# Experts' prelude: the shared experts' gated rows moved between the parts of the second comparison

## The edit

On VectorE, `choose` is cut into three functions, and in the second half the two gated rows of the shared expert (`hidden`, `low_h`) stand between its parts, ahead of `choice_kept(0)`, of the weights' chain and of the splits that follow. `choice_kept(1)` and the split of the second half of the down weights, `low_d(2)`, stand behind `most` and `low_w(SH + 2)`; `low_w(SH + 1)` moves ahead of the product with `total`. On ScalarE the cast `high_w(SH + 1)` comes behind `silu(0, 1)` and `high_d(E // 2, E)` behind `high_h(0, 1)`. On TensorE the waits follow: the first routed `gate_up` waits for one half of the transposed choice, and the second halves of `dsplit` and of `nselT` are waited for later. No operation is added or dropped.

```diff
--- before.py
+++ after.py
@@ -990,18 +990,21 @@
             project(0, 0)
             turned_choice(1)
             project(0, 1)
-            pe.wait_ge(nselT_ready, 2)
+            pe.wait_ge(nselT_ready, 1)
             pe.wait_ge(skip_in, 16)
             pe.wait_ge(wsplit, SH + 1)
             gate_up(0, SH)
             pe.wait_ge(sums_ready, 1)
             pe.matmul(ps_sum, ones[:, :], sums[:, :, :].rearrange("p a e -> p (a e)"), start=True, stop=True)\
                 .then_inc(sums_done, 1)
-            pe.wait_ge(dsplit, 3)
+            pe.wait_ge(dsplit, 2)
             for k in range(SH + 1, NX):
                 pe.wait_ge(wsplit, k + 1)
                 gate_up(0, k)
+                if k == SH + 1 + E // 2:
+                    pe.wait_ge(dsplit, 3)
                 project(0, k - 1)
+            pe.wait_ge(nselT_ready, 2)
             pe.wait_ge(xsplit, B)
             gate_up(1, 0)
             project(0, NX - 1)
@@ -1066,11 +1069,11 @@
             high_d(0, E // 2)
             sigmoid(1)
             silu(0, 0)
-            high_w(SH + 1)
             high_h(0, 0)
             silu(0, 1)
+            high_w(SH + 1)
+            high_h(0, 1)
             high_d(E // 2, E)
-            high_h(0, 1)
             high_w(SH + 2)
             high_w(SH + 3)
             for k in range(SH, NX):
@@ -1170,7 +1173,7 @@
                                              lb[:, :].rearrange("p (o e) -> p o e", o=1).broadcast_to([P, QT, E]), ALU.add)
                 last.then_inc(lg_copied, 1)
 
-            def choose(half):
+            def compare(half):
 
                 dve.wait_ge(score_done, half + 1)
                 ts = slice(8 * half, 8 * half + 8)
@@ -1181,8 +1184,14 @@
                 dve.tensor_tensor(beats[:, ts, :, :], other, own, ALU.is_gt)
                 link(dve.tensor_tensor(ties[:, ts, :, :], other, own, ALU.is_equal))
                 link(dve.tensor_tensor(ties[:, ts, :, :], ties[:, ts, :, :], before, ALU.mult))
+
+            def order_ranks(half):
+                ts = slice(8 * half, 8 * half + 8)
                 link(dve.tensor_tensor(beats[:, ts, :, :], beats[:, ts, :, :], ties[:, ts, :, :], ALU.add))
                 link(dve.tensor_reduce(rank[:, ts, :], beats[:, ts, :, :], AX_X, ALU.add))
+
+            def choose(half):
+                ts = slice(8 * half, 8 * half + 8)
                 if half == 0:
                     dve.wait_ge(xT_done, 2 * B)
                 dve.tensor_scalar(nsel[:, ts, 0:E], rank[:, ts, :], 1.5, None, ALU.is_gt).then_inc(nsel_ready, 1)
@@ -1198,31 +1207,33 @@
             dve.wait_ge(small_in, 16)
             logit_half(0)
             low_w(1)
+            compare(0)
+            order_ranks(0)
             choose(0)
             low_d(0, E, NX)
             logit_half(1)
+            compare(1)
+            hidden(0, 0)
+            order_ranks(1)
+            low_h(0, 0)
             choose(1)
+            hidden(0, 1)
             choice_kept(0)
+            low_h(0, 1)
+            low_w(SH)
             chosen = both[:, 1, :, :].rearrange("p e t -> p t e")
             weight = both[:, 0, :, :].rearrange("p e t -> p t e")
             link(dve.tensor_scalar(chosen, rank[:, :, :], 1.5, None, ALU.is_lt))
-            hidden(0, 0)
             link(dve.tensor_tensor(weight, score[:, :, :], chosen, ALU.mult))
-            low_h(0, 0)
             link(dve.tensor_reduce(total[:, 0, :], weight, AX_X, ALU.add))
-            low_w(SH)
             link(dve.tensor_scalar(total[:, 1, :], total[:, 0, :], 1e-8, None, ALU.add))
-            hidden(0, 1)
             link(dve.reciprocal(total[:, 0, :], total[:, 1, :]))
-            low_h(0, 1)
-            choice_kept(1)
+            low_w(SH + 1)
             link(dve.tensor_tensor(both[:, 0, :, :], both[:, 0, :, :],
                                    total[:, 0, :].rearrange("p (o t) -> p o t", o=1).broadcast_to([P, E, T]),
                                    ALU.mult))
             dve.tensor_reduce(sums[:, :, :], both[:, :, :, :], AX_X, ALU.add).then_inc(sums_ready, 1)
             low_d(1, 0, E // 2)
-            low_d(2, E // 2, E)
-            low_w(SH + 1)
 
             dve.wait_ge(sums_done, 1)
             dve.tensor_scalar(most[:, 0, :], ps_sum[:, E:2 * E], 1.0, None, ALU.max).then_inc(sum_read, 1)
@@ -1231,6 +1242,8 @@
             dve.tensor_tensor(most[:, 2, :], ps_sum[:, 0:E], most[:, 1, :], ALU.mult).then_inc(sum_read, 1)
             dve.wait_ge(sum_read, 2)
             low_w(SH + 2)
+            choice_kept(1)
+            low_d(2, E // 2, E)
             for k in range(SH, NX):
                 hidden(0, k)
                 if k + 3 < NX:
```

## What the kernel has to compute

```python
scores = sigmoid(xf @ gate_w.T + lb_bias)
topw, topi = top_k(scores, K)                     # K = 2 of E = 8
topw = topw / (topw.sum(-1, keepdims=True) + 1e-08)
out = 0
for e in range(E):
    m = topi == e
    sel = m.any(axis=-1)
    wmean = (topw * m).sum() / max(m.sum(), 1)    # one number per expert, over all tokens
    y = _mlp(xf, expert_gate_w[e], expert_up_w[e], expert_down_w[e])
    out = out + where(sel[:, None], y * wmean, 0)
out = out + _mlp(x, shared_gate_w, shared_up_w, shared_down_w)
# _mlp(x, g, u, d) = silu(x @ g.T) * (x @ u.T) @ d.T
```

## The kernel as it stood

| | |
|---|---|
| median of 3 runs | 792.64 us (792.63 to 795.87) |
| profiled execution | 792.79 us, span 790.9 us, mean granted clock 0.941 |
| TensorE matmul | 684.4 us busy (87%) |
| VectorE | 476.5 us busy (60%) |
| ScalarE | 357.8 us busy (45%) |
| GpSimd | 277.6 us busy (35%) |

### Profiler output for the unedited kernel

The page is one execution under the profiler, slowest core; times in us unless marked ns, Lnnn a source line. Parts: engine busy times, 40 slices in busy tenths (PEclk is TensorE's granted clock), DMA queues, the critical chain, the costliest instruction groups (busy, mean ns, idle before and its releaser), DMA issues. The chain is left out here.

```text
span 790.9 us, 10650 instructions
## 1 busy us (share of the span) xinstructions
PE 684.4 (87%) x3507; PEld 437.6 (55%) x3526; DVE 476.5 (60%) x863; ACT 357.8 (45%) x644; POOL 277.6 (35%) x454
## 2 busy tenths in 40 slices
PE   3699969999999996877999999996589999966886
PEld 1377634433334333745777777774376676842554
DVE  3577668888888831748734342434355546448985
ACT  0166735888888886334422232341313031102565
POOL 2355623434443450550001010101031436256897
PEclk9699986999999999998999999999799899996999
DMA  6001000000000004800110000000100000000001
GB/s 196 14 27 33 14 8 0 1 2 1 1 1 1 1 1 152 327 14 0 63 44 1 1 0 0 1 0 21 47 1 0 1 1 0 1 1 0 27 33 47
DMA packets 14104, 21.44 MB, mean 27 GB/s; under 512 B 2161, under 2 KB 11505, under 8 KB 13297
## 3 DMA queue, kind: packets, MB, share of 16 engines
q1 hardware_dynamic: 13200, 20.34, 7.6%
q10 hardware_dynamic: 864, 0.59, 0.3%
HBM read 18.83 MB, written 2.10 MB: 26 GB/s over the span
## 5 line engine op out<-in xcount | busy, mean ns | idle before, releaser
L569 DVE TENSOR_REDUCE mx<-ps_f 128x2 f32<-128x1024 f32 x128 | 151.5, 1220 | 31.4 <-PE ps_f L507 31.0
L645 ACT ACTIVATE prob<-ps_s 128x512 f32<-128x512 f32 x256 | 134.7, 609 | 34.4 <-PE ps_s L525 34.4
L525 PE MATMUL ps_s<-q_stacks,k_stacks 64*128 64x512 f32 x256 | 90.3, 484 | 6.0 <-ACT prob L645 3.5
L525 PEld LDWEIGHTS ps_s<-q_stacks,k_stacks 64*128 64x128 f32 x256 | 35.8, 188 | 87.2 <-ACT prob L645 71.1
L507 PE MATMUL ps_f<-k_stacks,q_stacks 64*128 64x512 f32 x256 | 63.8, 449 | 6.7 <-DVE mx L569 5.1
L534 PE MATMUL ps_o<-prob,vst 128*32 128x512 f32 x512 | 69.0, 612 | 0.0
L1043 ACT ACTIVATE qs<-ps_g 128x512 f32<-128x512 f32 x40 | 23.9, 599 | 86.1 <-PE ps_u L918 86.1
L1113 DVE SCALAR_TENSOR_TENSOR h<-ps_u,most,qs 128x512 f32<-128x512 f32 x32 | 24.0, 751 | 62.7 <-ACT qs L1043 62.7
L596 POOL TENSOR_TENSOR q_stacks<-minus,q_stacks 128x1024 fp32r<-128x1024 f32 x16 | 38.0, 2373 | 55.0 <-ACT minus L636 55.0
L172 POOL TENSOR_TENSOR norm_tmp_att<-st 128x4 f32<-128x4 f32 x4 | 1.0, 240 | 148.4 <-DVE st L1152 148.4
L1571 ACT ACTIVATE qs<-ps_SC,nmax 128x512 f32<-128x512 f32 x16 | 11.0, 687 | 74.3 <-DVE nmax L1459 74.2
(11 more groups left out here) (279 smaller groups left out, 1510.9 us busy)
## 6 DMA issues: line engine op xcount, KB each, us to landing
up<-in_up SPq DMA_DIRECT2D x10, 256.0 KB, 7.0
x<-in_x SPq DMA_DIRECT2D x4, 512.0 KB, 8.0
ctxT<-in_ctxT SPq DMA_DIRECT2D x16, 128.0 KB, 2.1
ks<-in_ctxTC SPq DMA_DIRECT2D x1, 2048.0 KB, 13.8
ks<-in_ctx SPq DMA_DIRECT2D x1, 2048.0 KB, 19.2
out<-x SPq DMA_DIRECT2D x16, 128.0 KB, 1.7
down<-in_down SPq DMA_DIRECT2D x1, 1280.0 KB, 6.3
ks<-in_wqv SPq DMA_DIRECT2D x1, 1024.0 KB, 21.2
```

What stands on the lines that cost most here:

```text
L525: pe.matmul(ps_s[n % 3][:, :], ks[rows(h), 2 * s + pair, kt * P:(kt + 1) * P], qs[rows(h), 2 * s + pair, :], start=True, stop=True).then_i ...
L569: dve.tensor_reduce(mx[:, f % 2, qt, 2 * pair:2 * pair + 2], ps_f[n % 2][:, :, :], AX_X, ALU.max).then_inc(used, 1)
L645: act.activation(prob[:, kt % 2, j, :], ps_s[n % 3][:, :], ACT.Exp, scale=SCALE)\
```

## Forecast, written ahead of the run

TensorE waits on VectorE's list up to the first routed experts' matmuls, then TensorE is the limit. 792.64 less 2.7 gives 789.9 us, range 788.3 to 792.5.

## Timing with the edit

The kernel needs nearly the same time, 0.35% less.

The changed kernel takes 791.23 us (median of 22 runs, 789.29 to 793.90) against 793.62 us of the kernel before (22 runs, 791.65 to 797.69): ratio 0.9965, 95% interval 0.9953 to 0.9977, so 2.8 us faster, with an interval of 1.8 to 3.7 us.

What follows compares the result with a forecast made beforehand.

Steps and rivals of the forecast that it cites:

- TensorE waits on VectorE's list, and the gate comes 4 us earlier: Ahead of the first shared projection TensorE idles 3.14 us for VectorE; reordering starts the first routed gate near 371, not 375.
- The first routed gated row at 378: VectorE makes this row only at about 378 us, after half the down split, mean weights, weight split and second copy.
- the low-part matmuls of the first routed projection at 381.1: TensorE's matmuls matching the first routed row's low part go at about 381.1 us instead of 383.78, 2.7 us earlier.
- Only 2.7 of the 4 us last, and they are carried to the end of the phase: VectorE's list leaves 2.7 us at the matching matmuls; TensorE, 146.29 of 150 us busy, then carries the gain whole.
- It matters little whether the clock falls again, since VectorE's list ends later: During the first routed gate, another fall of the granted clock would matter little, as VectorE's list ends later.
- The rival: New idle times at 378 to 381 bring low clock on full gates: 3.5 us lost, 793.5 us; no separate chance given.

## Afterwards

### Why the prediction held, and the step of it that failed

**What the prediction said, and the size.** It forecast 789.9 us, in 788.3 to 792.5, as 792.64 less 2.7 us. Measured are 791.23 us against 793.62, 2.8 us by the ratio 0.9965 (0.9953 to 0.9977). The absolute time is 1.3 us above the forecast, mostly because the kernel before has a median of 793.62 over 22 runs and not the 792.64 of its first three.

**The main cause.** VectorE makes the two shared gated rows earlier (the first at 365.53 instead of 367.60 us), so TensorE idles 1.14 us instead of 3.14 ahead of the first shared projection, and its clock no longer falls. The experts' phase, from its first to its last transposes, takes 198.19 us instead of 201.13. With one more wait that held TensorE ahead of that projection in the changed kernel (3.74 us idle), the phase took 202.89 us and the whole kernel 1.0039 of before, so the gain was gone.

**How much of it is the clock.** In the profiled executions 2.1 to 2.2 of the 2.94 us come back by the clock alone: with the old order untouched and 12 dummy matmuls in the idle gap the phase took 198.92 us, and with 16 in two gaps 199.04. The new order is worth the remaining 0.7 to 0.9 us at equal clock. The whole times don't confirm this split: the two filled kernels stand at 0.9996 (0.9976 to 1.0015) and 0.9986 (0.9971 to 1.0001) of before, and the first interval leaves out 2.2 us. The low clock of the kernel before lasted 6.8 us in its one profiled execution; with only the second copy of the choice and the second half of the down split postponed, and the same idle time (3.13 us), it lasted 3.4. So the clock's share can be smaller in other executions, and how the gain divides over all of them stays open.

**TensorE waits on VectorE's list, and the gate comes 4 us earlier: right.** The forecast was 371 for the first routed gate, and it starts at 370.90 instead of 374.99. The first routed gated row at 378 and the low-part matmuls of the first routed projection at 381.1 were measured at 377.62 and 380.76.

**Only 2.7 of the 4 us last, and they are carried to the end of the phase: right.** VectorE's list sets the first routed gated row in the changed kernel: it goes through the weights, a split, the second copy and the second half of the down split without a wait. That leaves 3.02 us at the low-part matmuls and 3.01 us at the last chunk's transposes: the way from the one to the other takes 163.02 us before and 163.03 after.

**"It matters little whether the clock falls again, since VectorE's list ends later": wrong.** The mean weights are read from a sum that TensorE makes behind the first routed gate, so a slow TensorE holds VectorE as well. Before the change VectorE waited 2.26 us for that sum; with the old order and the gap filled it did not wait, and the low-part matmuls came 2.27 us earlier after the first transposes. With the shared rows early and nothing postponed, where the clock fell on the first routed gate itself, VectorE waited 1.55 us. With the changed order and the added wait on TensorE the clock fell to 0.50 on the two shared projections, VectorE waited 3.14 us, and the low-part matmuls came 38.34 us after the first transposes; with that idle time filled by dummy matmuls VectorE waited 1.58 us and they came at 36.91. The phases were 202.89 and 199.90 us: 1.43 us of the difference are this low stretch, and the other 1.56 a second one behind the first routed expert. The whole times went the same way, 1.0039 (1.0020 to 1.0059) and 1.0000 (0.9981 to 1.0018) of before.

**Where the size was luck.** The forecast's time needs the clock to stay up, and it stayed at 1.00 in the changed kernel. Nothing in the prediction said that it would, and it was not safe: with the shared rows early and nothing postponed TensorE idled just as short ahead of the first shared projection (1.15 us), and the clock fell behind the next wait of 1.90 us. The prediction credited the whole gain to the order.

**The rival was no fancy, but its price was too high.** The prediction named a second low stretch at about 378 to 381 as the way to the other side, with 3.5 us lost. The changed kernel did not have it, although TensorE waits 1.03 and 0.49 us there. The kernel with the added wait had it from 383.3 to 386.7, and the kernel with only the postponing from 386.5 to 389.9. Each lasted 3.4 us and cost 1.5 to 1.6 us of the phase, not 3.5. The kernel with only the postponing was slower than before: phase 202.53 us, ratio 1.0058 (1.0039 to 1.0078), and most of these 4.6 us lie outside the phase and are not explained.

**Both parts of the change are needed.** With the rows early but nothing postponed the phase took 199.98 us: TensorE then stood 1.90 us for the second half of the choice, and the clock fell for 3.4 us on the first routed gate; the whole time was that of before (ratio 1.0002). With only the postponing the phase was 1.40 us longer than before.

The Trainium skill, page "TensorE: Matmul & The Clock Gate", section "What's actually happening", says that "the default state is throttled, and activity releases the throttle". The runs here agree: activity that computes nothing kept the granted clock at 1.00 where it had been 0.54. The same section of the Trainium skill calls the monitor's window free-running, so that one kernel can meet it at different points. In this case low stretches of 6.8 and of 3.4 us were seen behind idle times of 3.14 and 3.13 us, and behind the same two waits of 1.38 and 0.48 us the clock fell in one kernel and stayed at 1.00 in another, which is in keeping with that; that this makes the groups in the whole times is not shown.

### What to carry to other kernels

Price an idle gap of TensorE by what it does to the clock of the matmuls behind it, and not only by its own length: here a gap of 3.14 us brought 6.8 us at half speed, and filling it gave the phase 2.1 to 2.2 us with no other operation moved. Then ask the whole time as well, over many runs: here it gave 0.3 and 1.1 us, and did not confirm that gain. Before a slow stretch is called harmless because another engine is behind anyway, follow that engine's waits: here VectorE's mean weights hung on a sum queued behind the slow matmuls. When an order is changed, look at where the idle time goes, since moving only half of the work moved the gap (1.15 and 1.90 us) and let the clock fall further on.

### What the runs showed of the hardware

- The clock can fall though no single idle time is long. With the shared rows early and nothing postponed the longest wait in the stretch was 1.90 us, and the granted clock went to 0.50. In the changed kernel, with waits of 1.14, 0.16, 0.59, 1.03 and 0.49 us, it stayed at 1.00.
- The same waits can bring a fall or none. Behind 1.38 and 0.48 us, after some 7 us of the same matmuls at full clock, the granted clock fell to 0.50 for 3.4 us in the changed kernel with the added wait, and stayed at 1.00 in the one that had the dummy matmuls ahead of the first shared projection as well.
- Equal gaps need not cost the same, nor longer ones more: behind 3.14 us idle the low level lasted 6.8 us, behind 3.13 and behind 3.74 us only 3.4.
- The fall comes late. TensorE had begun again at 369.08 in the kernel before, and the window from 368 to 370 still shows 1.00; the low clock hit the work behind the gap.
- Executions differ outside any change: the phase began between 344.98 and 348.48 us, with the granted clock in 20 to 40 us between 0.67 and 0.83, and the part behind the phase took 232.7 to 236.3 us. For a gain of 2 us the phase and the whole times are both needed: the phase of one execution shows where the time goes, and only many executions show whether it arrives.
